# Attention on one core: VectorE's work dealt anew among its 16 maxima, routed rows normalised one step later and transposed in another bank

## The chip, the cores and the metric

The kernel runs on one core of a Trainium2 chip. The metric is the device time of one launch in microseconds (us); lower is better. The engines are TensorE (PE for its matmuls, PEld for its weight loads), VectorE (DVE), ScalarE (ACT), GpSimd (POOL) and SyncE (SP), each with its own in-order queue, tied together by semaphores.

## The reference, cut to what matters

16 sequences of 256 tokens, 128 features, pass six residual layers: routed experts, attention with rotary angles and a causal mask, routed experts twice, attention without a mask but with a norm of each head, routed experts.

```python
x = x + 0.5 * L0_ffn(layernorm(x))        # top 2 of 8 experts, capacity, gelu
x = x + L0_attn(layernorm(x))             # 16 heads of 8, rotary, decay, causal
x = x + 0.5 * L0_ffn(layernorm(x))
x = x + 0.5 * L1_ffn(layernorm(x))        # top 2 of 8 experts, silu
x = x + L1_attn(layernorm(x))             # 16 heads of 8, q, k, v normed per head
x = x + 0.5 * L1_ffn(layernorm(x))
# an attention: softmax(q k^T / sqrt(8) + bias) v, then @ Wo
# a router: logits = layernorm(x) @ W[128, 8]; the two largest; a place in the expert's queue
```

## The kernel before, in words

`attention_stage` runs twice: the first time with `causal` true, the second time with it false. In each, a software pipeline goes over the 16 sequences. Step s works on several of them at once: it adds the expert results into sequence s+3 (`dve_add_one`, L268) and takes its norm's statistics; it transposes and projects s+2 (L1472, L1480, `project_out` L1043); it splits queries and keys of s+1 into bf16 parts (`split_a`, `split_b`, `split_c`) and transposes them (`operands`, L1510); it makes the scores of s (L1531, bank pair psS) and their row maxima (`unit_max`, L1072); it makes the exponentials of s-1 (scores again, L1568, into psE; `unit_exp` on ACT, L1388) and weighs the values (L1592, psV); it divides, projects and adds the result of s-2 to the tokens (`divide`, `output` L1622 and L1626, `residual` L1113) and takes the router's norm of them; and it routes s-3: `routed_tiles` (transposes, L407), `logits` (L417), `choose`, `pe_P` (L465 to L469), `number`, and the scatter of rows by POOL (L542).

A step has 16 units of scores. psS has two buffers, so TensorE may start the scores of unit n+2 only when VectorE has taken the maximum of unit n; psE has two as well, freed by ACT's exponential. TensorE's queue is in order: scores n+2, exponent scores n+1, then what `step` puts at unit n. VectorE's queue is in order too: `step` names by hand what stands between one maximum and the next.

At the end of a step VectorE takes `max_rows` (L1078, L1079), copies the last operand to KT (L1093), copies half of the queries with their maxima to QM (L1086; ACT copies the other half, L1371), copies oT (L1099), and, before, normalised the routed rows of s-2 into `a_route_out` (`dve_norm`: the ids, L339, then two times L342). TensorE meanwhile makes the queries' transposes (L1550), the first scores of the next step, and then the transposes of those rows (L407) into bank psA, ahead of the first exponent scores.

POOL has in a step: in the second attention `scale_heads` (L973, L977, L981) and `scale_values` (L989); `left_of_a`, `left_of_b` (L997, L1001); the two `pool_rstd` (L332); the scatter; `rotate` (first attention) or `refine` (second).

## Time and profile before

| | |
|---|---|
| median of 3 runs | 1872.27 us (1866.45 to 1875.46) |
| profiled execution | 1875.89 us, of which the span of the instructions is 1873.9 us |
| busy, share of the span | PE 72%, DVE 60%, ACT 38%, POOL 47% |
| granted TensorE clock, mean | 0.843 of full |
| first attention, middle steps | 343.9 to 637.4 us from the span's start |
| second attention, middle steps | 1227.9 to 1571.7 us |

The page averages over ten stages with different limits, so it is read by stage: which engine idles in the middle steps of each attention, before which line, and what ended that idle time. "Idle before" is the time that an engine stood still ahead of a group of instructions; the engine and line behind it is what released it.

### The profile page before, as it was taken

To read this page: it belongs to the slowest core of one execution; us is meant where nothing else is said; L and a number is where in the kernel's file an instruction comes from. 1 tells how busy PE (TensorE), PEld (TensorE's weight loads), DVE (VectorE), ACT (ScalarE), POOL (GpSimd) and SP (SyncE) were. 2 spreads that over 40 slices of the span, in tenths; PEclk is the share of its full clock that TensorE was granted. 3 is DMA by queue.
4 is the path that set the end of the run, shared out by engine and by line. 5 is a ranking of instruction groups with operands and counts; after the bars stand their busy time and mean duration, and the time that the engine had idled before them with its cause. 6 is when DMAs were issued, how large, how long until landed. Compare 5 with 4: busy or idle time off the path is not lost. (4 is left out here: it accounts for less than half of the span.)

```text
span 1873.9 us, 34599 instructions
## 1 busy us (share of the span) xinstructions
PE 1343.1 (72%) x10630; PEld 870.9 (46%) x10630; DVE 1124.0 (60%) x4074; ACT 704.9 (38%) x1370; POOL 876.5 (47%) x1148
## 2 busy tenths in 40 slices
PE   3359939989988857982348854777778778848980
PEld 2249914444444437982237741333333333327770
DVE  6622256887887642228844436877777877544445
ACT  1112225666666522220012212655555555412220
POOL 5745534454444333555745653343434353125550
PEclk9999967999999977995569985887777787759995
DMA  9212216442000001223237650000000000026664
GB/s 301 91 51 70 70 42 161 114 120 70 22 17 11 13 18 55 71 62 96 63 108 203 201 161 23 12 13 18 17 17 17 11 12 8 11 65 189 194 182 142
DMA packets 105370, 146.31 MB, mean 78 GB/s; under 512 B 14192, under 2 KB 84336, under 8 KB 105264
## 3 DMA queue, kind: packets, MB, share of 16 engines
q1 hardware_dynamic: 85824, 107.07, 20.9%
q0 software_dynamic: 17408, 35.82, 5.6%
q10 hardware_dynamic: 2032, 2.10, 0.4%
q8 instruction: 56, 0.92, 0.2%
q14 instruction: 50, 0.41, 0.1%
HBM read 80.53 MB, written 64.40 MB: 77 GB/s over the span
## 5 line engine op out<-in xcount | busy, mean ns | idle before, releaser
L1388 ACT ACTIVATE a_PT<-a_psE 128x512 f32<-128x512 f32 (+1 forms) x512 | 273.1, 545 | 249.4 <-PE a_psE L1568 235.3
L1072 DVE TENSOR_REDUCE a_mx<-a_psS 128x2 f32<-128x512 f32 (+1 forms) x512 | 309.0, 617 | 42.3 <-PE a_psS L1531 39.4
L1531 PE MATMUL a_psS<-a_KT,a_QT 54*128 54x256 bf16 (+1 forms) x1024 | 197.6, 294 | 71.3 <-DVE a_mx L1072 54.0
L1568 PE MATMUL a_psE<-a_QM,a_KT 56*128 56x256 bf16 (+1 forms) x1024 | 199.5, 291 | 2.4 <-ACT a_QM L1371 0.9
L1930 PE MATMUL e_psH<-e_rowsT,e_w 128*128 128x256 f32 x640 | 164.5, 402 | 40.6 <-DVE e_rowsT L1970 24.0
L2009 POOL DMA_INDIRECT slots_y<-e_y,e_ids x160 | 155.2, 970 | 46.6 <-issue 25.8
L1592 PE MATMUL a_psV<-a_PT,a_vx 128*32 128x256 f32 (+1 forms) x2048 | 173.2, 409 | 2.4 <-ACT a_PT L1388 2.4
L1961 ACT ACTIVATE e_sg<-e_psH,e_w 128x256 f32<-128x256 f32 x160 | 67.1, 470 | 230.8 <-PE e_psH L1930 158.6
L1531 PEld LDWEIGHTS a_psS<-a_KT,a_QT 54*128 54x128 bf16 x1024 | 59.9, 99 | 196.7 <-issue 112.5
L1930 PEld LDWEIGHTS e_psH<-e_rowsT,e_w 128*128 128x128 f32 x640 | 120.2, 198 | 64.5 <-DVE e_rowsT L1970 26.3
L1844 POOL DMA_INDIRECT slots_y<-e_y,e_ids x128 | 124.3, 971 | 48.3 <-POOL e_ids L1842 28.8
L1808 ACT ACTIVATE e_hT<-e_psH 128x1024 f32<-128x1024 f32 x64 | 65.5, 1024 | 181.8 <-PE e_psH L1780 181.8
L1780 PE MATMUL e_psH<-e_rowsT,kept_w 128*128 128x256 f32 x512 | 126.7, 392 | 2.2 <-DVE e_rowsT L1825 2.2
L1789 PE MATMUL e_psY<-kept_w,e_hT 128*128 128x128 f32 x1024 | 124.5, 275 | 0.0
L1789 PEld LDWEIGHTS e_psY<-kept_w,e_hT 128*128 128x128 f32 x1024 | 119.5, 192 | 0.1
L1970 DVE COPY e_rowsT<-e_psT 128x256 f32<-128x256 f32 x80 | 33.9, 424 | 126.3 <-PE e_psT L1923 73.6
L1780 PEld LDWEIGHTS e_psH<-e_rowsT,kept_w 128*128 128x128 f32 x512 | 95.6, 197 | 14.7 <-DVE e_rowsT L1825 3.7
L1001 POOL TENSOR_TENSOR a_left<-a_left,a_ext 128x512 f32<-128x512 f32 x32 | 37.1, 1158 | 133.1 <-DVE a_ext L1061 133.1
L997 POOL TENSOR_TENSOR a_left<-a_qk,a_ext 128x512 f32<-128x512 f32 x32 | 37.0, 1157 | 120.4 <-DVE a_ext L1057 120.4
L1939 PE MATMUL e_psY<-e_w,e_hT 128*128 128x128 f32 x640 | 86.7, 279 | 1.9 <-DVE e_hT L1975 1.9
L1825 DVE COPY e_rowsT<-e_psT 128x256 f32<-128x256 f32 x64 | 27.2, 425 | 99.6 <-PE e_psT L1772 99.6
L540 POOL TENSOR_TENSOR a_rows<-a_rows,no_rows 128x4 int32<-128x4 int32 x32 | 6.3, 197 | 170.7 <-DVE a_rows L530 170.7
(344 smaller groups left out, 3039.7 us busy)
## 6 DMA issues: line engine op xcount, KB each, us to landing
e_w<-in_pack SPq DMA_DIRECT2D x80, 450.0 KB
slots_x<-tail SPq DMA_DIRECT2D x8, 2193.0 KB
e_rows<-slots_x SPq DMA_DIRECT2D x80, 129.0 KB
e_rows<-spans_x SPq DMA_DIRECT2D x64, 129.0 KB
a_got<-slots_y SPq DMA_DIRECT2D x32, 256.0 KB
t_got<-slots_y SPq DMA_DIRECT2D x32, 256.0 KB
slots_y<-e_y,e_ids POOLq DMA_INDIRECT x288
spans_x<-tail SPq DMA_DIRECT2D x4, 1032.0 KB, 9.7
```

The source lines that it names most:

```text
L1072: nc.vector.tensor_reduce(mx[u][:, t, 4 * g + r:4 * g + r + 3:2], psS[c % 2][:, :, 0:cols], AX, ALU.max).then_inc(s_max, 1)
L1388: nc.scalar.activation(PT[:, c % 4, :, q0:SEQ], psE[c % 2][:, :, q0:SEQ], ACT.Exp).then_inc(s_e, 1)
L1531: ins = nc.tensor.matmul(psS[c % 2][:, hh, 0:cols], QT[u][64 * r:64 * r + MAXR, k, t * P:(t + 1) * P], KT[u][64 * r:64 * r + MAXR, k, 0:co ...
L1568: ins = nc.tensor.matmul(psE[c % 2][:, hh, q0:SEQ], KT[u][64 * r:64 * r + MAXR + 2, k, kt * P:(kt + 1) * P], QM[64 * r:64 * r + MAXR + 2, ...
L1592: last = nc.tensor.matmul(psV[g // 2][32 * quad:32 * quad + 32, g % 2, q0:SEQ], vx[u][:, kt, head, :], PT[:, c % 4, hh, q0:SEQ], start=(kt ...
L1780: last = nc.tensor.matmul(psH[j % 2][:, c, :], w[:, j // KEPT_TILES, c * P:(c + 1) * P], rowsT[:, j % 2, :], start=True, stop=True)
L1789: last = nc.tensor.matmul(psY[j % 2][:, s * D:(s + 1) * D], hT[:, j % 2, c, s * P:(s + 1) * P], w[:, j // KEPT_TILES, UP + c * D:UP + (c + ...
L1844: pool.indirect_dma_start(slots_out, bass.IndirectOffsetOnAxis(ap=ids[:, j % U, s:s + 1].bitcast(U32), axis=0), y[:, j % U, s, :], None).t ...
L1930: last = nc.tensor.matmul(psH[u % 2][:, c, :], w[:, u, c * P:(c + 1) * P], rowsT[:, u % 2, :], start=True, stop=True)
L1939: last = nc.tensor.matmul(psY[u % 2][:, s * D:(s + 1) * D], hT[:, u % 2, c, s * P:(s + 1) * P], w[:, u, DOWN0 + c * D:DOWN0 + (c + 1) * D] ...
L1961: ins = nc.scalar.activation(sg[:, u % 2, c, :], psH[u % 2][:, c, :], ACT.Silu, bias=w[:, u, B1 + c:B1 + c + 1])
L2009: pool.indirect_dma_start(slots_out, bass.IndirectOffsetOnAxis(ap=ids[:, u, s:s + 1].bitcast(U32), axis=0), y[:, u, s, :], None).then_inc( ...
```

## The change

The diff moves work in `attention_stage` and adds none to the data path:

- The two `tensor_scalar` that normalise the routed rows (`dve_rows`) leave the end of the step and stand in the next one, behind the first and the second maximum. The copy of their ids (`dve_ids`) stands behind maximum 10.
- Their transposes go from the top of TensorE's step, into psA, to unit 2, into psD. Logits and prefix counts get their own columns of psD (`psL`, `psP`), and a semaphore `s_xr` says that the residual has left psD.
- VectorE's other work is spread differently over the intervals between maxima: all of `choose` behind maximum 7, `number` behind 9 to 11, the attention norm's statistics from behind 6 and 7 to behind 13 and 14, and the router norm's statistics from behind 12 to behind 14.
- On TensorE `tiles`, `back`, `divided` come one unit earlier, `logits` and `pe_P` two later.
- On ACT the copies follow; `operands_out` 0 and 1 come earlier among the exponentials, `heads_log` and `heads_rsqrt` later.
- On POOL `rotate` goes ahead of the scatter, `pool_rstd` of s+3 behind it in the second attention.

```diff
@@ Norm, Route
-    def dve_apply(self, dve, b, u, w=None):
...
+    def dve_ids(self, b, w):
         self.nc.vector.tensor_copy(self.out[:, w, :, :, D].bitcast(I32), self.keep.ids[:, bass.ds(b * TPB, TPB), :])
+    def dve_rows(self, dve, b, u, w, t):
+        if t == 0:
+            wait(dve, self.s_rstd, b + 1)
+        x = self.keep.x[:, bass.ds(b * TPB + t, 1), :]
+        ins = self.nc.vector.tensor_scalar(
+            self.out[:, w, t, :, 0:D], x.to_broadcast([P, TOPK, D]),
+            self.mv[:, u, t, 0:1], self.rstd[:, u, t:t + 1], ALU.subtract, ALU.mult)
+        if t == TPB - 1:
+            ins.then_inc(self.s_out, 1)
@@ attention_stage
+        s_xr = sem("residual")
+        psL, psP = psD[:, 256:384], psD[:, 384:512]
@@ POOL step
+                if has(s + 2) and causal:
+                    rotate(s + 2, u)
+                if has(s - 3) and not causal:
+                    route.pool_scatter(pool, chain, s - 3, v)
                 if has(s + 3):
                     norm.pool_rstd(pool, s + 3, v)
-                if has(s - 3):
-                    route.pool_scatter(pool, chain, s - 3, v)
                 if has(s - 2):
                     route.norm.pool_rstd(pool, s - 2, u)
-                if has(s + 2) and causal:
-                    rotate(s + 2, u)
+                if has(s - 3) and causal:
+                    route.pool_scatter(pool, chain, s - 3, v)
@@ VectorE step
                 maxima(0, 1)
+                rows(0)
+                maxima(1, 2)
+                rows(1)
...
+                maxima(7, 8)
+                for n in range(5):
+                    do(choose, n)
+                maxima(8, 9)
...
                 if has(s - 2):
                     residual(s - 2)
-                    route.norm.dve_stats(dve, link, s - 2, u)
+                maxima(13, 14)
+                if has(s - 2):
+                    link.sync()
+                    dve.sem_inc(s_xr, 1)
+                do(stats, 0)
                 if has(s + 2) and not causal:
                     head_var(s + 2, u)
-                maxima(13, 16)
+                do(stats, 1)
+                maxima(14, 15)
+                if has(s - 2):
+                    route.norm.dve_stats(dve, link, s - 2, u)
+                do(stats, 2)
+                maxima(15, 16)
...
-                if has(s - 2):
-                    route.dve_norm(dve, s - 2, u, u)
@@ ACT step
-                exps(13, 14)
+                exps(11, 12)
+                if has(s + 3):
+                    tokens_out(s + 3, v)
+                exps(12, 13)
+                if has(s + 1):
+                    operands_out(s + 1, v, 0)
+                exps(13, 15)
+                if has(s + 1):
+                    operands_out(s + 1, v, 1)
+                if has(s + 2) and not causal:
+                    heads_log(s + 2)
+                exps(15, 16)
...
@@ TensorE
                 if n == 2:
+                    if has(b - 4):
+                        pe.wait_ge(route.s_A, b - 3)
                     if has(b - 3):
-                        pe.wait_ge(route.norm.s_var, b - 2)
+                        pe.wait_ge(s_xr, b - 2)
...
-                if has(s - 3):
-                    routed_tiles(s - 3, v)
...
-                    if n == 2 and has(s + 2):
+                    if n == 1 and has(s + 2):
                         tiles(s + 2, u)
-                    if n == 3 and has(s - 3):
-                        logits(s - 3, v)
-                    if n == 4 and has(s - 2):
+                    if n == 2 and has(s - 3):
+                        routed_tiles(s - 3, v)
+                    if n == 3 and has(s - 2):
                         back(s - 2, u, 1)
```

Three places in the order of instructions, all of the second attention around step 3. Line numbers of the changed kernel differ: L1085 is the maximum there, L344 the normalised rows, L1557 and L1595 the two kinds of scores, L416 the routed transposes. First VectorE, from the end of step 2 into step 3, before:

```order
L1078 TENSOR_SCALAR a_ext<-a_mx 128x2x16
L1079 SCALAR_TENSOR_TENSOR a_ext<-a_mx,a_ext 128x2x16
L1093 COPY a_KT<-a_psV 128x8x64
L1086 COPY a_QM<-a_psA 128x8x64
L1099 COPY a_oT<-a_psV 128x512
L339 COPY a_route_out<-ids 128x4
L342 TENSOR_SCALAR a_route_out<-x_res,a_route_mv,a_route_rstd 128x2x128 x2
L219 ISA
L1072 TENSOR_REDUCE a_mx<-a_psS 128x2
L259 COPY a_gate_b<-gates 128x4
L268 SCALAR_TENSOR_TENSOR x_res<-a_got,a_gate_b,x_res 128x128
L1072 TENSOR_REDUCE a_mx<-a_psS 128x2 x2
```

The same place, changed:

```order
L1106 COPY a_KT<-a_psV 128x8x64
L1099 COPY a_QM<-a_psA 128x8x64
L1112 COPY a_oT<-a_psV 128x512
L219 ISA
L1085 TENSOR_REDUCE a_mx<-a_psS 128x2
L344 TENSOR_SCALAR a_route_out<-x_res,a_route_mv,a_route_rstd 128x2x128
L1085 TENSOR_REDUCE a_mx<-a_psS 128x2
L344 TENSOR_SCALAR a_route_out<-x_res,a_route_mv,a_route_rstd 128x2x128
L1085 TENSOR_REDUCE a_mx<-a_psS 128x2
L1119 RECIPROCAL a_den<-a_psV 128x16
L1120 TENSOR_TENSOR a_o<-a_psV,a_den 128x128
```

Three instructions between the copy of oT and the first maximum are gone from there; two of them stand behind the first two maxima, and the gate and the first addition have gone further down. Next, TensorE at the same place, before:

```order
L1550 MATMUL a_psA<-a_identb,a_ext 128x128 x8
L1550 MATMUL a_psD<-a_identb,a_ext 128x128 x8
L1531 MATMUL a_psS<-a_KT,a_QT 128x256 x4
L407 MATMUL a_psA<-ident,a_route_out 128x128 x2
L1568 MATMUL a_psE<-a_QM,a_KT 128x256 x2
L1531 MATMUL a_psS<-a_KT,a_QT 128x256
```

And changed:

```order
L1577 MATMUL a_psD<-a_identb,a_ext 128x128 x8
L1557 MATMUL a_psS<-a_KT,a_QT 128x256 x4
L1595 MATMUL a_psE<-a_QM,a_KT 128x256 x2
L1557 MATMUL a_psS<-a_KT,a_QT 128x256
L1595 MATMUL a_psE<-a_QM,a_KT 128x256
```

The transposes of the routed rows no longer stand between the first scores and the first exponent scores. Last, VectorE in the tail of step 3, from the residual to the last maximum, before:

```order
L1113 TENSOR_TENSOR x_res<-a_psD,x_res 128x256
L312 BN_STATS a_route_stats<-x_res 128x6 x2
L317 BN_AGGR a_route_mv<-a_route_stats 128x2 x2
L321 TENSOR_SCALAR a_route_vare<-a_route_mv 128x2
L1050 TENSOR_REDUCE a_hv<-a_pt 128x96
L1052 TENSOR_SCALAR a_hv<-a_hv 128x96
L1072 TENSOR_REDUCE a_mx<-a_psS 128x2 x3
```

And changed:

```order
L1126 TENSOR_TENSOR x_res<-a_psD,x_res 128x256
L1085 TENSOR_REDUCE a_mx<-a_psS 128x2
L312 BN_STATS a_attn_stats<-x_res 128x6 x2
L1063 TENSOR_REDUCE a_hv<-a_pt 128x96
L1065 TENSOR_SCALAR a_hv<-a_hv 128x96
L317 BN_AGGR a_attn_mv<-a_attn_stats 128x2 x2
L1085 TENSOR_REDUCE a_mx<-a_psS 128x2
L312 BN_STATS a_route_stats<-x_res 128x6 x2
L317 BN_AGGR a_route_mv<-a_route_stats 128x2 x2
L321 TENSOR_SCALAR a_route_vare<-a_route_mv 128x2
L321 TENSOR_SCALAR a_attn_vare<-a_attn_mv 128x2
L1085 TENSOR_REDUCE a_mx<-a_psS 128x2
```

A maximum now follows the residual at once, the other two come between the statistics, and the attention norm's statistics have joined this stretch.

## Rows read from the trace of the kernel before

**Rows 1.** Windows, middle steps: busy of PE, PEld, DVE, ACT, POOL, then PE clock.
```profile
343.90:637.40 293.50, 263.02 (x2879) 134.67 (x2878) 231.52 (x807) 188.37 (x402) 142.25 (x177) 0.99 0.19 50
1227.90:1571.70 343.80, 269.09 (x2311) 128.09 (x2311) 258.95 (x760) 192.45 (x376) 147.61 (x188) 0.78 0.05 15
```

**Rows 2.** Groups of lines on PE, second attention, middle steps: busy, mean ns, idle before.
```profile
L1531 PE MATMUL a_psS<-a_KT,a_QT 54*128 54x256 bf16 x352 | 78.6, 335 | 51.3 <-DVE a_mx L1072 39.9 <-issue 11.0 <-ACT a_PT L1388 0.4
...
L407 PE MATMUL a_psA<-ident,a_route_out 128*128 128x128 f32 x22 | 4.9, 305 | 21.1 <-DVE a_route_out L342 21.1
```

**Rows 3.** First attention: a group on PE, what ended L407's idle time, one output (timeline).
```profile
L1523 PE MATMUL a_psS<-a_masks,a_identb 128*128 128x256 bf16 x192 | 51.7, 279 | 9.6 <-DVE a_mx L1072 8.6
...
  DVE a_route_out L342: 10.0, 11
...
535.43 0.71 PE L1626 MATMUL a_psD<-a_par,a_onT 128*128 128x128 f32 x4
```

**Rows 4.** Timeline of all engines where one step of the second attention begins.
```profile
1421.77 1.01 ACT L1371 COPY a_QM<-a_psD 128x1024 bf16<-128x1024 bf16 x1 [0.71 <-PE a_psD L1550]
1422.31 0.71 DVE L339 COPY a_route_out<-ids 128x4 int32 x1
1422.93 1.12 DVE L342 TENSOR_SCALAR a_route_out<-x_res,a_route_mv,a_route_rstd 128x256 f32 x2
...
1423.97 0.68 DVE L1072 TENSOR_REDUCE a_mx<-a_psS 128x2 f32<-128x512 f32 x1
...
1424.20 0.41 PE L407 MATMUL a_psA<-ident,a_route_out 128*128 128x128 f32 x2 [2.14 <-DVE a_route_out L342]
...
1424.54 0.56 PE L1568 MATMUL a_psE<-a_QM,a_KT 56*128 56x256 bf16 x3
```

**Rows 5.** Timeline, the rest of the same step: PE.
```profile
1433.94 0.28 PE L1531 MATMUL a_psS<-a_KT,a_QT 54*128 54x256 bf16 x1 [1.89 <-DVE a_mx L1072]
...
1440.54 0.39 PE L1531 MATMUL a_psS<-a_KT,a_QT 54*128 54x256 bf16 x1 [0.58 <-DVE a_mx L1072]
...
1443.10 1.06 PE L1626 MATMUL a_psD<-a_par,a_onT 128*128 128x128 f32 x4
...
1447.58 0.28 PE L1531 MATMUL a_psS<-a_KT,a_QT 54*128 54x256 bf16 x1 [1.32 <-DVE a_mx L1072]
```

**Rows 6.** Groups of lines on DVE, second attention, middle steps.
```profile
L1072 DVE TENSOR_REDUCE a_mx<-a_psS 128x2 f32<-128x512 f32 x177 | 117.7, 682 | 4.5 <-PE a_psS L1531 4.4
L268 DVE SCALAR_TENSOR_TENSOR x_res<-a_got,a_gate_b,x_res 128x128 f32 (+1 forms) x40 | 19.0, 476 | 2.2 <-DVE a_gate_b L259 2.1
L1043 DVE SCALAR_TENSOR_TENSOR a_pr<-a_psA,a_attn_rstd,a_par 128x384 f32<-128x384 f32 x22 | 13.6, 618 | 33.4 <-PE a_psA L1480 33.4
L342 DVE TENSOR_SCALAR a_route_out<-x_res,a_route_mv,a_route_rstd 128x256 f32 (+1 forms) x22 | 12.1, 590 | 0.0
...
L1057 DVE CAST a_ext<-a_qk 128x512 bf16<-128x512 f32 x11 | 4.6, 420 | 0.0
...
L443 DVE MATCH_VALUE_LOAD a_top_i<-a_top,a_lg 128x8 f32 x22 | 1.7, 77 | 0.0
```

**Rows 7.** Timeline, first attention: POOL and DVE on SBUF at the same moment.
```profile
523.05 1.16 POOL L997 TENSOR_TENSOR a_left<-a_qk,a_ext 128x512 f32<-128x512 f32 x1 [3.39 <-DVE a_ext L1057]
523.22 1.13 DVE L268 SCALAR_TENSOR_TENSOR x_res<-a_got,a_gate_b,x_res 128x128 f32 x1
```

**Rows 8.** Windows over one whole step of the second attention: PE busy, granted clock.
```profile
1418.20:1424.60 6.40, 4.21 (x57) 1.00 0.00 0
1424.60:1428.00 3.40, 3.40 (x27) 0.51 0.00 0
1428.00:1434.80 6.80, 4.91 (x52) 1.00 0.12 39
1434.80:1445.10 10.30, 9.49 (x63) 0.50 0.04 13
1445.10:1448.70 3.60, 2.27 (x32) 1.00 0.11 37
```

138 lines of the change are left out of this document (59 added, 79 removed).

## The prediction

> **What bounds it now.** I read the windows of the two attentions first, then which waits TensorE has in them, and last the timeline of one step. In the windows, 12 steps of the first take 293.5 us, 24.5 each, and 11 of the second take 343.8, 31.3 each; the granted clock is 0.99 of full in the first and 0.78 in the second [rows 1]. In the first TensorE is busy 263.0 of 293.5: it is the bound, with 2.5 us of gaps a step. In the second it is busy 269.1 of 343.8 and VectorE 259.0: 24.5 and 23.5 us a step out of 31.3. Neither is full. They wait for one another in turn: TensorE stood 39.9 us for maxima and 21.1 for the routed rows, 5.5 us a step [rows 2], and VectorE 33.4 us for the projections [rows 6].
>
> One step shows the places. At its start TensorE has made the first scores by 1422.06 (2.14 before 1424.20) and then waits for the rows, because VectorE copies ids and normalises until 1424.05; the exponent scores behind them in its queue could have started when ACT's half of QM was there, at 1422.78, and start at 1424.54 [rows 4]. VectorE's own first maximum begins at 1423.97 although its scores were ready two us before. Later come stalls of 1.89 us before one unit's scores (VectorE is in a long interval with a projection, a division and part of `choose`) and of 1.32 us in the tail (statistics and `head_var` stand between the residual and maximum 13) [rows 5]. In the first attention the same places cost 10.0 us in 12 steps for the rows and 8.6 for maxima, 1.6 a step [rows 3].
>
> **The change, part by part.** The sum is made against the profiled execution, 1875.9 us, which is 0.2% above the median of the runs shown, 1872.3; I take the difference over to the median.
>
> *Start of a step, second attention.* The copy of the ids (0.71) and two normalisations (1.12) leave VectorE's path to the first maximum, and the transposes (0.41) leave TensorE's path to the exponent scores [rows 4]. Exponent scores can start at 1422.78 in place of 1424.54: 1.76 us. The maximum starts when the copy of oT ends, 1.6 earlier. What is late next is ACT's copy of QM, which bounds this start whatever VectorE does: 0.7 us of TensorE's wait stay. I take 1.75.
>
> *From the first maximum to the end of `output`.* Before: 1424.65 to 1444.16, 19.5 us [rows 4, 5]. After, `output` needs maximum 10, and from the first to the tenth VectorE has 10 maxima (6.82), two normalisations (1.18), four additions (1.90), two projections (1.24) and 21 smaller operations between 0.42 and 0.08 us, 4.3 together: 15.5 us by their means, with those two as the first and last of their kind [rows 6]. The 41 groups of this view, laid end to end, make 26.8 us a step where VectorE is busy 23.5 [rows 1], since neighbours overlap; in that ratio 15.5 becomes 13.6, and with small gaps between dependent ones 14.2. Behind maximum 10 follow scores, value matmuls and `output`, which at the lower clock took 3.6 us, from 1440.54 to 1444.16 [rows 5]; I take 2.9, as part of it may run at the higher. Together 17.1. For collisions with POOL I add 0.3, giving 17.4, so 2.1 us less than before. Taken at nothing: TensorE's shifted `tiles`, `back`, `divided`, `logits`, `pe_P`, since each stands behind scores whose maximum comes after the VectorE work it waits for; and the new waits on `s_xr` and `s_A`, which are signalled before TensorE reaches the third operand at unit 14.
>
> *Tail.* The attention norm's statistics, some 0.9 us, come into it, and the 1.32 stall goes. `max_rows` ends about as late as before, and ACT's three operand copies, queued among the last exponentials, end where they did. I take nothing, with 0.9 either way. Were ACT's cover gone, the 0.9 would be paid.
>
> *Given back.* VectorE cannot run without a wait through 16 units with two score buffers: it waited 3.0 us a step for projections alone [rows 6], and a TensorE at half clock brings them late. I keep 0.7 of the gain back. So 1.75 + 2.1 - 0.7 = 3.15 us a step, 11 steps: 35. The last two steps have the router's part but not all of the rest: 1.75 each, 3.5.
>
> *First attention.* TensorE is the bound at the higher clock. The exponent scores start 0.5 earlier, as ACT's half of QM already bounds them more closely there, and of the maxima's 0.7 us a step some 0.2 comes back; lower bound nothing, upper the 1.6 us of [rows 3]. 0.7 in 13 steps: 9. POOL's `rotate` and scatter change places with no one waiting.
>
> *Ends.* In each attention's last steps nothing covers the normalisation: 1.5 us lost in all.
>
> Sum: 35 + 3.5 + 9 - 1.5 = 46 us; 1876 becomes 1830, and the median 1872 becomes **1826**.
>
> **Rivals.**
>
> *The rows meet POOL* (0.08). Where POOL and VectorE both work on SBUF, an addition, 0.48 us in the mean [rows 6], takes 1.13 and ends just after POOL's instruction, which began first [rows 7]. The normalised rows now stand where POOL runs `scale_heads`, pieces of up to 1.3 us; their mean of 590 ns shows they already meet such pieces [rows 6], and so most of this is in the sum. Were both blocked for a whole piece, the step would gain 1.9 in place of 3.15, the sum be 32 and the time 1840. The Trainium skill (SBUF — State Buffer, section on the two separate sides) says that GpSimd and certain VectorE instructions share a port pair as an exclusive lock, and that the loser fully blocks; by that rule the blocked case is the one to expect, and the trace agrees on the addition.
>
> *The clock comes up* (0.18). In the step of [rows 8] the clock is down from 1424.6 to 1428.0 and from 1434.8 to 1445.1, and each fall follows one of the two longest stalls, 2.14 and 1.89; the 1.32 is not followed by one. Both long stalls go. TensorE's 24.3 us are 11.4 at full and 12.9 at half clock; the same four matmuls of `output` take 1.06 us at half [rows 5] and 0.71 at full [rows 3], 1.5 times as long, so all of it at full would be 20 us. VectorE's 23.5 would be the bound, a step near 26.6, 4.7 us less: 52 + 3.5 + 12 - 1.5 = 66, or 1806. Against it: the wait for QM, then two more for the first maxima, stand close together at the start. The Trainium skill (TensorE: Matmul & The Clock Gate, Part 1) says the throttled state is the default and activity releases it, which favours this rival; that falls follow stalls is what the trace shows too.
>
> *Only the start of the step is won* (0.17). The intervals are level but the same work, and VectorE meets a slow TensorE in each: what the middle gives is lost to waits for projections and the output. Then 1.2 us in 13 steps and 4 in the first attention: 20 us, 1852.
>
> *Nothing comes* (0.08). ACT's chain of exponentials and copies sets the step: the exponent scores start earlier and wait at the fourth value buffer. Against it: ACT is busy 192 of 344 us [rows 1]. 1866 to 1876.
>
> *Slower, by the clock* (0.09). With no long stall but a small one everywhere, the clock could stay down: TensorE's work at half clock throughout is 11.4 x 1.5 + 12.9 = 30.0 us a step, and with the waits at the start (0.7), in the tail for ACT's copies and for a late maximum, some 3 as an estimate, 33, 1.7 more than now: 11 x 1.7 less 9 from the first attention is 10 us more, 1882. It decides once about nine tenths of the step run at half clock, against 0.45 now [rows 8]. For it: VectorE becomes the bound. Against it: the clock came up in stretches where TensorE had no stall, and half clock itself takes the stalls away.
>
> **How the numbers follow.** Forecast as summed, 1810 to 1845: 0.40. With the five rivals the cases give faster 0.83 (0.40 + 0.08 + 0.18 + 0.17), within 0.5% 0.08, slower 0.09; 0.5%, 9 us, is about what a measurement of this kernel can tell from no change. The range reaches over the forecast, most of the clock rival and the lower gain: 1798 to 1860.
>
> **What would show it.** Right: no idle time ahead of the routed transposes; the wait of the exponent scores at a step's start for QM, about 0.7 us; the 1.89 and 1.32 stalls gone and L1072's counterpart ending under 25 us of TensorE's idle time in 11 steps; steps near 28.1 in the second attention and 23.8 in the first. Wrong: steps of 31 with the same idle time spread over more places; normalised rows at over a us each; a clock mean under 0.7 there.

## The result and the profile after

The changed kernel takes 1912.93 us (median of 10 runs, 1897.89 to 1919.28); the kernel before takes 1873.19 beside it. The ratio is 1.0199, 95% interval 1.0168 to 1.0230: 2% slower, where I had forecast 2.5% faster. The profiled execution has a span of 1910.5 us. Page of the changed kernel, TensorE's share and the granted clock in 40 slices:

```profile
PE 1352.3 (71%) x10630; PEld 880.8 (46%) x10630; DVE 1137.6 (60%) x4074; ACT 706.0 (37%) x1370; POOL 876.9 (46%) x1148
...
PEclk9999957988888887599655999579899889959995
```

Windows of the changed kernel over the same steps as [rows 1], 12 of the first attention and 11 of the second (busy PE, PEld, DVE, ACT, POOL, then clock, DMA share, GB/s):

```profile
352.50:712.90 360.40, 293.51 (x2861) 148.50 (x2859) 246.49 (x807) 190.78 (x402) 136.35 (x169) 0.87 0.16 41
1306.90:1613.80 306.90, 240.88 (x2289) 118.04 (x2290) 254.99 (x759) 188.52 (x372) 147.59 (x187) 0.90 0.06 17
```

The two attentions went opposite ways. The second takes 306.9 us for 343.8, 27.9 a step for 31.3: what was forecast (28.1). The first takes 360.4 for 293.5, 30.0 a step for 24.5, where 23.8 was forecast. From the first `max_rows` of an attention to its last, all 15 intervals, the first lost 75.9 us (357.2 to 433.1) and the second won 43.6 (443.0 to 399.4).

*Second attention.* Its groups on TensorE and VectorE (busy, mean ns, idle before and what ended it):

```profile
L1595 PE MATMUL a_psE<-a_QM,a_KT 56*128 56x256 bf16 x352 | 69.5, 288 | 34.0 <-ACT a_PT L1410 15.2 <-issue 12.9 <-ACT a_QM L1393 4.2
...
L1557 PE MATMUL a_psS<-a_KT,a_QT 54*128 54x256 bf16 x352 | 66.1, 287 | 29.6 <-DVE a_mx L1085 27.3 <-ACT a_PT L1410 1.3
...
L416 PE MATMUL a_psD<-ident,a_route_out 128*128 128x128 f32 x22 | 5.9, 358 | 0.0
```

```profile
L1085 DVE TENSOR_REDUCE a_mx<-a_psS 128x2 f32<-128x512 f32 x176 | 119.8, 682 | 0.4 <-remote 0.2
L344 DVE TENSOR_SCALAR a_route_out<-x_res,a_route_mv,a_route_rstd 128x256 f32 (+1 forms) x22 | 20.0, 910 | 0.0
...
L1056 DVE SCALAR_TENSOR_TENSOR a_pr<-a_psA,a_attn_rstd,a_par 128x384 f32<-128x384 f32 x22 | 13.4, 610 | 1.6 <-PE a_psA L1504 1.6
```

The 21.1 us of idle time ahead of the routed transposes are 0.0, and those ahead of the scores 29.6 for 51.3 [rows 2]. VectorE's wait for projections is 1.6 for 33.4 and its wait for maxima 0.4 [rows 6]: VectorE, idle 84.8 us in the window before, is idle 51.9 now. The new waits of the exponent scores in this window, up to 3.2 us, follow the scatter of the routed rows (four indirect transfers in a row by GpSimd, here 1357.3 to 1362.2) at the turn of a step:

```profile
1359.94 0.62 PE L1536 MATMUL a_psV<-a_identb,a_ext 128*128 128x128 bf16 x8
...
1363.08 1.01 ACT L1386 COPY a_QT<-a_psV 128x1024 bf16<-128x1024 bf16 x1 [3.19 <-remote]
...
1364.64 0.39 PE L1595 MATMUL a_psE<-a_QM,a_KT 56*128 56x256 bf16 x2 [3.21 <-ACT a_PT L1410]
```

TensorE's transposes end at 1360.56 by the record, and ScalarE, idle, takes them up 2.5 us later. The first attention shows the same thing, larger.

*First attention.* The same view there:

```profile
L1587 PE MATMUL a_psE<-a_masks,a_identb 128*128 128x256 bf16 x191 | 59.5, 312 | 42.7 <-issue 17.8 <-ACT a_QM L1393 15.8 <-ACT a_PT L1410 5.6
...
L1549 PE MATMUL a_psS<-a_masks,a_identb 128*128 128x256 bf16 x192 | 57.0, 307 | 23.9 <-DVE a_mx L1085 23.8
```

The wait for maxima is 23.9 us for 9.6 [rows 3], and 42.7 stand ahead of the exponents' masks, L1587: 15.8 are put down to the copy of the queries, L1393, and 17.8 to no release that the profile shows. The timeline of the changed kernel at the start of one step in the first attention shows that wait:

```profile
565.09 1.06 POOL L551 DMA_INDIRECT spans_x<-a_route_out,a_rows  x1 [0.29 <-POOL a_rows L549]
...
565.76 0.62 PE L1577 MATMUL a_psA<-a_identb,a_ext 128*128 128x128 bf16 x8
...
566.22 0.61 PE L1577 MATMUL a_psD<-a_identb,a_ext 128*128 128x128 bf16 x8
...
566.98 0.28 PE L1557 MATMUL a_psS<-a_KT,a_QT 54*128 54x128 bf16 x4
...
567.98 0.69 DVE L1099 COPY a_QM<-a_psA 128x512 uint32<-128x512 uint32 x1 [1.77 <-PE a_psD L1577]
...
568.97 0.96 POOL L551 DMA_INDIRECT spans_x<-a_route_out,a_rows  x1 [0.30 <-issue]
569.57 1.01 ACT L1393 COPY a_QM<-a_psD 128x1024 bf16<-128x1024 bf16 x1 [3.42 <-remote]
...
570.84 0.39 PE L1587 MATMUL a_psE<-a_masks,a_identb 128*128 128x256 bf16 x1 [3.57 <-ACT a_QM L1393]
570.97 0.42 DVE L1085 TENSOR_REDUCE a_mx<-a_psS 128x2 f32<-128x256 f32 x1 [1.70 <-remote]
```

TensorE's transposes of the queries end, as its records have it, at 566.4 and 566.8 and the first scores at 567.3. VectorE takes up the first at 567.98, ScalarE the second at 569.57, VectorE the scores at 570.97: 1.6, 2.7 and 3.7 us after those ends. The engines were free, but for VectorE's two copies until 569.26 ahead of the scores; 1.7 of the 3.7 are idle. The work that comes late ended within the four indirect transfers by which GpSimd scatters the routed rows, 565.09 to 569.93, and the last of it is taken up 1.0 us behind them. Where the scatter stood before, some 7 us ahead of a step's end, the kernel before shows a smaller form of it (timeline, the step ending at 541 us):

```profile
537.07 0.27 PE L1531 MATMUL a_psS<-a_KT,a_QT 54*128 54x256 bf16 x1
537.07 0.27 PE L1568 MATMUL a_psE<-a_QM,a_KT 56*128 56x256 bf16 x1
...
537.66 0.60 ACT L1388 ACTIVATE a_PT<-a_psE 128x512 f32<-128x512 f32 x1 [2.28 <-PE a_psE L1568]
537.72 0.69 DVE L1072 TENSOR_REDUCE a_mx<-a_psS 128x2 f32<-128x512 f32 x1
...
538.91 0.27 PE L1531 MATMUL a_psS<-a_KT,a_QT 54*128 54x256 bf16 x1
...
539.88 1.29 DVE L1072 TENSOR_REDUCE a_mx<-a_psS 128x2 f32<-128x512 f32 x2 [1.47 <-PE a_psS L1531]
```

The row at 539.88 holds two maxima. The first is that of the scores that ended at 537.34; VectorE was free from 538.41, so it stood idle for 1.47 us beside scores that were ready by the record. The second is that of the scores that ended at 539.18. The semaphore records of both traces, matched in order to the 256 units of the first attention (two records are missing before and one after), say the same of all steps. Away from a scatter the signal of a unit's scores comes 0.01 us after their end in the median (204 signals before, 232 after; none over 0.05). From the third microsecond of a scatter until 1 us behind it, it comes up to 2.57 us late before and up to 3.71 after. VectorE's and ScalarE's own signals in those same microseconds come 0.01 us after their instructions wherever there is a record; some are missing there (from a scatter's start until 1 us behind it, in the kernel before, 8 of 60 for VectorE's maxima and 20 of 49 for ScalarE's exponentials). So TensorE's results come late; nothing shows the same of the others'.

*`rotate`.* The other long wait in these steps, 1.36 us ahead of the scores' masks in most of them, stands where `rotate` now runs. VectorE's groups of the changed kernel, first attention:

```profile
L498 DVE SCALAR_TENSOR_TENSOR a_before_sum<-a_before,meet 128x16 f32<-128x16 f32 x12 | 8.1, 672 | 0.0
L337 DVE COPY a_route_out<-ids 128x4 int32 (+1 forms) x12 | 8.0, 670 | 0.0
...
L539 DVE CAST a_rows<-a_rows_f 128x4 int32<-128x4 f32 x12 | 6.6, 548 | 0.4
```

```profile
554.68 0.76 POOL L961 TENSOR_TENSOR a_pt<-a_pr,a_cosn 128x256 f32<-128x256 f32 x1
554.75 0.72 DVE L498 SCALAR_TENSOR_TENSOR a_before_sum<-a_before,meet 128x16 f32<-128x16 f32 x1
...
556.31 0.28 PE L1549 MATMUL a_psS<-a_masks,a_identb 128*128 128x256 bf16 x1 [1.36 <-DVE a_mx L1085]
```

Three operations of 4 or 16 elements a partition take 0.55 to 0.67 us each; L498 begins just behind an instruction of `rotate` and ends with it.

### The profile page after: what moved, and what is told of

Read it like the earlier page. It is cut to its first block and busy times, and to the rows that moved or that the text cites. A ratio compares the mean times of both kernels' runs of the same rounds, so it can differ in the third digit from the quotient of the medians.

```text
span 1910.5 us, 34573 instructions
## 1 busy us (share of the span) xinstructions
PE 1352.3 (71%) x10630; PEld 880.8 (46%) x10630; DVE 1137.6 (60%) x4074; ACT 706.0 (37%) x1370; POOL 876.9 (46%) x1148
## 5 line engine op out<-in xcount | busy, mean ns | idle before, releaser
L1085 DVE TENSOR_REDUCE a_mx<-a_psS 128x2 f32<-128x512 f32 (+1 forms) x512 | 311.8, 616 | 40.7 <-PE a_psS L1557 24.4
L1595 PE MATMUL a_psE<-a_QM,a_KT 56*128 56x256 bf16 (+1 forms) x1024 | 197.8, 284 | 42.3 <-ACT a_PT L1410 17.8
L1557 PE MATMUL a_psS<-a_KT,a_QT 54*128 54x256 bf16 (+1 forms) x1024 | 187.9, 282 | 45.5 <-DVE a_mx L1085 40.2
L1949 PEld LDWEIGHTS e_psH<-e_rowsT,e_w 128*128 128x128 f32 x640 | 119.3, 196 | 63.5 <-DVE e_rowsT L1989 24.8
L1557 PEld LDWEIGHTS a_psS<-a_KT,a_QT 54*128 54x128 bf16 x1024 | 56.0, 97 | 165.1 <-issue 75.3
L1587 PE MATMUL a_psE<-a_masks,a_identb 128*128 128x256 bf16 x256 | 79.7, 312 | 50.5 <-issue 19.9
L1549 PE MATMUL a_psS<-a_masks,a_identb 128*128 128x256 bf16 x256 | 76.6, 310 | 29.6 <-DVE a_mx L1085 28.9
L1844 DVE COPY e_rowsT<-e_psT 128x256 f32<-128x256 f32 x64 | 27.2, 425 | 102.7 <-PE e_psT L1791 102.7
```

The lines of the kernel that those rows point to most:

```text
L1085: nc.vector.tensor_reduce(mx[u][:, t, 4 * g + r:4 * g + r + 3:2], psS[c % 2][:, :, 0:cols], AX, ALU.max).then_inc(s_max, 1)
L1557: ins = nc.tensor.matmul(psS[c % 2][:, hh, 0:cols], QT[u][64 * r:64 * r + MAXR, k, t * P:(t + 1) * P], KT[u][64 * r:64 * r + MAXR, k, 0:co ...
L1587: nc.tensor.matmul(psE[c % 2][:, :, kt * P:(kt + 1) * P], identb[:, :], masks[:, 1, :].unsqueeze(1).to_broadcast([P, 2, P]), start=True, s ...
L1595: ins = nc.tensor.matmul(psE[c % 2][:, hh, q0:SEQ], KT[u][64 * r:64 * r + MAXR + 2, k, kt * P:(kt + 1) * P], QM[64 * r:64 * r + MAXR + 2, ...
L1949: last = nc.tensor.matmul(psH[u % 2][:, c, :], w[:, u, c * P:(c + 1) * P], rowsT[:, u % 2, :], start=True, stop=True)
```

## The experiments

Theory A: the place of the scatter makes the first attention long. Theory B: the place of `rotate` does. Theory C: the new order of VectorE, ScalarE and TensorE costs there. "Steps" are the 12 and the 11 of the windows above, from each run's profile; ratios are to the kernel before, beside it on the same chip. The stages between the attentions take 498 to 524 us in these profiles, the expert stage among them 139 to 149 in kernels that do not differ there, so the parts are read from the steps and the whole from the ratio. Steps of the same attention code repeat within 0.4 us in the first attention (before and e4) and within 1.3 in the second (27.7 to 29.0). e9, e10, e12, e13, e14 and e18 leave out the routed rows of the first attention or store them in fixed places: their output is another, the expert stage behind takes other rows too, and their ratios are not to be set against the others.

| | ratio (95% interval) | first, us a step | second |
|---|---|---|---|
| before | 1 | 24.5 | 31.3 |
| changed | 1.020 (1.017 to 1.023) | 30.0 | 27.9 |
| e1 scatter early, `rotate` last | 1.000 (0.997 to 1.002) | 27.6 | 27.8 |
| e2 `rotate`, scatter, roots | 1.004 (1.001 to 1.007) | 27.2 | 27.8 |
| e3 before, GpSimd as changed | 1.041 (1.034 to 1.048) | 30.1 | 30.8 |
| e4 first as before, second as changed | 0.977 (0.972 to 0.981) | 24.1 | 28.5 |
| e5 scatter mid-step, first | 1.017 (1.010 to 1.024) | 29.9 | 27.9 |
| e6 scatter mid-step, both | 1.042 (1.038 to 1.046) | 29.8 | 31.2 |
| e7 before, scatter mid-step | 1.024 (1.020 to 1.029) | 27.1 | 31.1 |
| e8 as e4, scatter mid-step in the first | 0.996 (0.994 to 0.999) | 27.7 | 28.1 |
| e9 changed, no scatter in the first | 0.983 (0.977 to 0.988) | 25.3 | 28.2 |
| e10 before, no scatter in the first | 0.993 (0.989 to 0.996) | 23.8 | 30.7 |
| e11 changed, scatters spread in the first | 0.989 (0.983 to 0.995) | 25.6 | 28.2 |
| e12 changed, rows stored by SyncE | 0.986 (0.980 to 0.991) | 25.4 | 27.7 |
| e13 as e9, `rotate` last | 0.967 (0.961 to 0.974) | 23.8 | 28.1 |
| e14 as e9, operand copies later | 0.975 (0.967 to 0.984) | 24.8 | 27.7 |
| e15 as e4, scatters spread in the first | 0.978 (0.971 to 0.986) | 24.3 | 28.2 |
| e16 as e15, spread in the second too | 0.974 (0.967 to 0.981) | 24.3 | 27.9 |
| e17 changed, only GpSimd mended | 0.974 (0.970 to 0.978) | 23.8 | 28.9 |
| e18 changed, plain transfers by GpSimd | 0.988 (0.982 to 0.994) | 25.5 | 29.0 |

**GpSimd's order alone, undone and done (e1 to e4).** e1 and e2 reorder the changed kernel's GpSimd step in the first attention, e3 gives that step as changed to the kernel before, e4 puts the two kernels' attentions together.

```diff
@@ e1, POOL step, first attention
+                if has(s - 3):
+                    route.pool_scatter(pool, chain, s - 3, v)
                 if has(s + 3):
                     norm.pool_rstd(pool, s + 3, v)
                 if has(s - 2):
                     route.norm.pool_rstd(pool, s - 2, u)
+                if has(s + 2) and causal:
+                    rotate(s + 2, u)
@@ e2: rotate, pool_scatter, the two pool_rstd
@@ e3: kernel before with rotate ahead of pool_rstd(s + 3), pool_scatter last
```

> The changed kernel with GpSimd's step in the first attention in this order: scatter of the routed rows, the two reciprocal roots, and `rotate` last, as it stood before up to one place. Theory A (the scatter, which in the changed kernel runs over the start of a step beside the copies of the queries, holds the other engines up there, 2.6 to 4.2 us a step): the first attention's steps come back from 30.7 to 24 to 26 us, the second keeps its 27.9, and the time is about 1913 - 13 x 5.5 = 1840 us. Theory B (`rotate` in the middle of the step collides with VectorE's work): the same move takes that away too, 1850 to 1865. Theory C (the order on ScalarE and VectorE, not GpSimd's, makes the first attention's steps long): steps stay over 29 us, 1895 to 1915.

> The changed kernel with GpSimd's order in the first attention `rotate`, scatter, the two reciprocal roots: `rotate` stays in the middle of the step as in the changed kernel, the scatter no longer waits for the attention's variance and should end before the step does. Theory A (the scatter's place): about as the kernel with the scatter early, 1840 to 1855 us, no wait over 1.5 us ahead of the exponents' first masks. Theory B (`rotate`'s place): little better than the changed kernel, 1890 to 1913, steps of 29 us or more. Theory C (ScalarE's and VectorE's order): 1895 to 1915.

> The kernel before with only GpSimd's order of the first attention changed, to that of the changed kernel: `rotate` ahead, the scatter last. Theory A: the scatter now stands over the start of a step here too, steps grow from 24.4 to 28 or more, the time is 1873 + 13 x 3.5 = 1918 us or above (1900 to 1940). Theory B (`rotate` mid-step): 1 to 2 us a step, 1885 to 1900. Theory C: the order on GpSimd costs nothing by itself, 1865 to 1880.

> The first attention exactly as before, the second exactly as changed. All theories: the second attention's gain stands alone, its steps fall from 31.2 to about 27.9 us, and the first's stay at 24.4: 1873 - 45 = 1828 us, 1820 to 1840. If the second attention's gain hung on something that the first hands over (the clock's state, the spans), it would be above 1850.

e3 settles the direction: GpSimd's order, alone, makes the kernel before 4.1% slower and its first attention as long as the changed kernel's, 30.1 us a step. Its window and one start of a step (VectorE's copy waits 4.18 us for transposes that end, by the record, at 524.95):

```profile
344.40:706.10 361.70, 308.24 (x2864) 149.61 (x2862) 222.99 (x807) 195.77 (x403) 137.28 (x169) 0.81 0.16 40
```

```profile
524.34 0.61 PE L1512 MATMUL a_psV<-a_identb,a_ext 128*128 128x128 bf16 x8
...
526.26 0.96 POOL L542 DMA_INDIRECT spans_x<-a_route_out,a_rows  x1 [0.30 <-issue]
...
528.04 0.69 DVE L1095 COPY a_KT<-a_psV 128x512 uint32<-128x512 uint32 x1 [4.18 <-remote]
```

e4 shows the second attention's gain by itself, 2.3%. But e1 and e2 brought back only half of the first attention, 27.6 and 27.2 us a step where theory A had 24 to 26. In both the scatter begins some 6.4 us ahead of `max_rows`, where it begins 6.6 to 7.1 ahead in the kernel before, and GpSimd's order in e1 is nearly the old one. One difference shows in the trace: who waits for TensorE there. ScalarE's first copy of an operand, before and in e1 (12 steps each):

```profile
L1364 ACT COPY a_QT<-a_psV 128x1024 bf16<-128x1024 bf16 x12 | 12.1, 1009 | 4.9 <-PE a_psA L1510 4.9
```

```profile
L1384 ACT COPY a_QT<-a_psV 128x1024 bf16<-128x1024 bf16 x12 | 12.1, 1012 | 39.2 <-remote 21.2 <-PE a_psA L1534 18.0
```

The change has moved this copy ahead among the exponentials, so that ScalarE now stands waiting for transposes while a scatter runs: 2.0 to 4.3 us a step in e1.

**The scatter in the middle (e5 to e8).** If only the start of a step mattered, the middle would be a good place.

```diff
@@ e5, POOL step, behind left_of_b (first attention; e6 both; e7, e8 in the kernel before's step)
+                if has(s - 4) and causal:
+                    route.pool_scatter(pool, chain, s - 4, u)
@@ and no pool_scatter(s - 3) but for the last sequence
```

> The changed kernel with one move: in the first attention the scatter of a batch is issued a step later, right after GpSimd's `left_of_b` (behind the fourth to seventh maximum), so that it runs in the middle of a step, far from both the end with its operands and the start with the queries' copies. Theory A (TensorE's results reach the others late while a scatter's rows move, and this costs where a single chain of handovers stands): nothing single stands there, the first attention's steps fall from 30.7 to 24.5 to 26 us and the time to 1913 - 13 x 5.5 = 1840 us, better than with the scatter 6 us ahead of the step's end. Theory C (what was left after the scatter was early, some 3 us a step over 24.4, comes from VectorE's and ScalarE's new order, not from the scatter): steps stay at 27.5 to 28, about 1870 us on the scale of 1873 for the kernel before.

> The same move in both attentions of the changed kernel. Theory A: in the second attention the scatter stands 5 to 6 us ahead of the step's end in the changed kernel, and ends beside the operands' transposes; moved to the middle it gives back up to 1 us a step there too, 10 us under the kernel with the move in the first alone. Against it: the scatter holds GpSimd for 4.84 us at a place where `refine` and the scaling of heads may be waited for; if so, the second attention's steps grow from 27.9 to 29 or more and this kernel is 10 us or more slower than the one with the move in the first alone.

> The kernel before with the scatter issued a step later, right after `left_of_b`, in both attentions. Theory A: maxima in the second half of a scatter start 0.7 us late in the kernel before; away from the step's end this is free: 0 to 0.7 us a step, ratio 0.99 to 1.0. Theory B (GpSimd's load in the middle collides with VectorE's): slower, ratio 1.0 to 1.01. Theory C: no change.

> The first attention of the kernel before, but with its scatter a step later after `left_of_b`; the second attention as changed, untouched. Against the kernel with the first attention quite as before (ratio 0.977): theory A 0 to 10 us better, ratio 0.970 to 0.977; if the scatter in the middle costs there, above 0.98.

All four missed what theory A expected. In e5 and e7 the other forecasts missed too; e6 and e8 came out as the case against said. A scatter in one piece behind `left_of_b` lengthens the first attention's steps by 2.6 us even in the kernel before (e7). In the second it costs 3.3 us a step in the changed kernel (e6, 31.2 for 27.9) and nothing in the kernel before (e7, 31.1 for 31.3). One group of VectorE and one of TensorE in e5's first attention:

```profile
L337 DVE COPY a_route_out<-ids 128x4 int32 (+1 forms) x12 | 3.0, 253 | 17.9 <-DMA spans_x<-a_route_out,a_rows 17.9
```

```profile
L1551 PE MATMUL a_psS<-a_masks,a_identb 128*128 128x256 bf16 x192 | 55.3, 298 | 57.3 <-DVE a_mx L1087 52.5 <-issue 4.3
```

In three steps the ids of a later sequence wait for the scatter to land, 17.9 us together. And TensorE waits 57.3 us for maxima where it was 23.9, with a stall of 2.3 to 4.4 us in eleven of the twelve steps: VectorE takes the scores late, and TensorE, with two score buffers, waits for that in turn. In e7 it is the first operation on TensorE's prefix counts that waits 3.0 to 4.4 us in seven of the twelve steps; in e10, below, which has no scatter, it waits 0.6 to 1.2. So the delay is not special to the start of a step. These waits fit the reading that it is lost wherever the next engine waits for TensorE, and that the kernel before had its scatter where VectorE and ScalarE still had work in hand.

**Without the scatter, in pieces, by another queue (e9 to e12).**

```diff
@@ e9 (changed), e10 (before): pool_scatter in the first attention (the edit of the expert stage is left out here)
+        if self.idle:
+            pool.sem_inc(self.s_scat[w], 16 * TPB * TOPK)
+            return
@@ e11: transfer 0 behind rotate; in the next step 1 behind left_of_a, 2 and 3 behind left_of_b
@@ e12: as e9, but SyncE stores the rows
+                    for k in range(TPB * TOPK):
+                        sp.dma_start(slots_out[b * SEQ * TOPK + k * P:b * SEQ * TOPK + (k + 1) * P, :],
+                                     route.norm.out[:, b % 2, k // TOPK, k % TOPK, :])...
```

> The changed kernel without the four scatters of each batch in the first attention (its routed rows are not stored; so that the expert stage behind it reads defined rows it takes others, and writes none of its results back in their places: the output is another). Theory A (while a scatter's rows move, TensorE's results reach the other engines 0.2 to 3.7 us late, and that is what makes the changed kernel's first attention long): steps of the first attention fall from 30.7 to 25 us or less, waits ahead of the queries' copies go to under 0.3 us, and the time is about 1913 - 13 x 6 = 1835 us. Theory C (the new order of the engines costs by itself): the stalls at the start of a step go, but steps stay at 27 us or more, 1860 us or more.

> The kernel before without the same scatters (output as in the kernel above: routed rows not stored in the first attention). Theory A: a scatter costs about 1 us a step here; steps 23.4 to 24.2 instead of 24.4, ratio 0.99 to 1.0. The difference between this kernel and the changed one without scatters is what the new order is worth with the scatter's effect taken out: my prediction had it at 0.7 us a step in the first attention and 3.15 in the second, 46 us in all.

> The changed kernel with the first attention's four scatters of a batch issued apart: the first one behind `rotate`, before the reciprocal roots, the second in the next step behind `left_of_a`, the last two behind `left_of_b`. Theory A in the form `each scatter delays TensorE's results by up to 1 us, added up only where they stand together`: no stall over 1.5 us, steps 26 to 27.5, 1860 to 1875 us. In the form `the delay of a scatter is lost wherever it stands`: steps stay near 29 to 30, 1895 to 1915.

> The changed kernel with the same rows of the first attention stored by four plain transfers of SyncE's queue a batch in place of GpSimd's indirect ones, at the same time in the step (they go to fixed places, so the output is another, as in the kernels without scatters). If the bytes moving delay TensorE's results: as the changed kernel, steps 30 us. If it is GpSimd's software-made descriptors: as the kernel without scatters, within 0.5 us a step.

Windows of e9 and of e10:

```profile
349.00:652.70 303.70, 265.13 (x2860) 139.03 (x2859) 242.75 (x806) 188.77 (x402) 92.84 (x125) 0.97 0.16 39
```

```profile
344.60:630.30 285.70, 260.90 (x2864) 134.31 (x2862) 235.58 (x806) 191.67 (x403) 94.64 (x128) 0.97 0.16 40
```

The scatter costs the changed kernel 4.7 us a step (30.0 to 25.3) and the kernel before 0.65. Half of the 4.7 is TensorE's busy time, 265.1 us for 293.5 in 12 steps, at a clock of 0.97 for 0.87; the rest is its waits. e12 stores the same bytes by SyncE's queue and stands at 25.4: moving the rows is not what costs. (Its transfers do not run at the start of a step, as I had written, but begin some 5 us ahead of its end, beside the operands' transposes; there the scatter in one piece costs 1.9 us a step with `rotate` mid-step, e2 against e9, and 3.8 with `rotate` last, e1 against e13, below.) e11 shows that the four transfers cost little apart, 0.3 us a step. And 1.5 us a step between e9 and e10 are still not the scatter's.

**`rotate` and ScalarE's copies (e13, e14).**

```diff
@@ e13: as e9, and in POOL's step rotate(s + 2, u) last
@@ e14: as e9, ACT step, first attention
-                exps(12, 13); operands_out(s + 1, v, 0); exps(13, 15); operands_out(s + 1, v, 1); exps(15, 16)
+                exps(12, 14); operands_out(s + 1, v, 0); exps(14, 16); operands_out(s + 1, v, 1)
```

> The changed kernel without scatters in the first attention (routed rows not stored, as in the earlier kernel of that kind; output another), and with `rotate` last on GpSimd there. Theory B (`rotate` beside VectorE's lump of ids and row numbers slows its short operations, which gives the 1.36 us wait ahead of the scores' masks each step): that wait falls under 0.7 us, the steps from 25.8 to 24.5 to 25 us, 10 us less in all. Against it (the lump is too long by itself, or `rotate` is slowed by the start of the step as much): steps 25.5 to 26.5.

> The changed kernel without scatters in the first attention (output another, as above), and with ScalarE's copies of the first two operands there one exponent later, as in the kernel before. If these copies ahead of the last exponents make VectorE wait 1.0 to 1.8 us for the last operand at a step's start and TensorE 0.5 us for an exponent: steps 25.0 to 25.4 from 25.8. If not: 25.6 to 26.4, since the transposes of the last operand wait for the first copy and now come later.

e13 stands at 23.8 us a step, which is e10, the kernel before without its scatter. Its window, and the three operations again (there L500, L337, L541):

```profile
348.40:633.70 285.30, 256.10 (x2861) 135.97 (x2859) 232.04 (x807) 188.73 (x402) 97.01 (x131) 1.00 0.17 42
```

```profile
L541 DVE CAST a_rows<-a_rows_f 128x4 int32<-128x4 f32 x12 | 2.0, 170 | 0.4
...
L500 DVE SCALAR_TENSOR_TENSOR a_before_sum<-a_before,meet 128x16 f32<-128x16 f32 x12 | 2.0, 169 | 0.0
L337 DVE COPY a_route_out<-ids 128x4 int32 (+1 forms) x12 | 2.0, 165 | 0.0
```

672, 670 and 546 ns (L500, L337, L541 in e9) have become 169, 165 and 170, together 1.4 us a step, and the wait ahead of the scores' masks falls from 1.36 to 0.81 us. I had expected 24.5 to 25; with the scatter out, `rotate`'s place costs the whole 1.5. Beside a scatter in one piece moving it back wins nothing (e1 27.6, e2 27.2), so the costs of the two do not simply add. The price: beside the start of a step `rotate` lengthens the normalised rows, 628 ns for 406 each, which nobody waits for. The Trainium skill (SBUF — State Buffer, section on the two separate sides) describes an exclusive lock between GpSimd and VectorE operations in a two-port mode or with two SBUF inputs, held for the whole instruction. Three operations that last about as long as the `rotate` instruction beside them are of that kind; that it is this lock no run here shows. e14's 0.5 us a step is of the size expected of it, but e13 has the copies where the changed kernel has them and no loss is left there. So the new order of the other engines costs nothing by itself. Together with a scatter in one piece it does: at much the same place that scatter costs 0.65 us a step in the old order (before against e10) and 3.8 in the new one (e1 against e13).

**Mended (e15 to e17), and what in the scatter delays (e18).**

```diff
@@ e17: changed kernel, POOL step only, both attentions
+                if has(s - 4):
+                    route.pool_scatter(pool, chain, s - 4, u, 1, 2)    # between left_of_a and left_of_b
...
+                if has(s - 4):
+                    route.pool_scatter(pool, chain, s - 4, u, 2, 4)    # behind left_of_b
+                if has(s - 3):
+                    route.pool_scatter(pool, chain, s - 3, v, 0, 1)
                 # the two pool_rstd
+                if has(s + 2) and causal:
+                    rotate(s + 2, u)
@@ e18: as e9, but four plain dma_start of the same rows, issued by POOL in the scatter's place
```

> First attention as in the kernel before, with its four scatters spread (the first at its old place, the second in the next step behind `left_of_a`, two behind `left_of_b`); second attention as changed. Without any scatter the first attention's steps are 23.9 us, with them in one lump 24.4; by `spread, each delays TensorE by up to 1 us where two units are ahead`: 23.6 to 24.4 us, ratio 0.972 to 0.978 (it was 0.977 with the lump). By `in the middle it costs most`, as with the whole scatter behind `left_of_b`: 25.5 or more, ratio above 0.985.

> As the kernel above, and the scatters spread in the changed second attention too. There the lump stands 6.5 us ahead of a step's end; if spreading pays as in the changed first attention, its steps fall from 27.9 to 27 us, ratio 0.970 or less. If GpSimd's work (heads scaled, values scaled) is waited for at the places where the single scatters now stand, steps grow to 28.5 or more, ratio above 0.982.

> The changed kernel with GpSimd's step alone mended: `rotate` last in the first attention, and in both attentions the scatters spread (first one at its place ahead of the reciprocal roots, the second in the next step behind `left_of_a`, two behind `left_of_b`). By the parts measured so far: first attention 24.0 to 24.6 us a step (23.8 without scatters and `rotate` last, 0.3 to 0.5 for the scatters spread), second 27.9: ratio 0.970 to 0.976. If `rotate` over the start of a step pushes the two scatters behind `left_of_b` against the ids' write, whose wait is then 1 us or more: first attention 25.5 or more, ratio above 0.98.

> The changed kernel with the four indirect transfers of a batch in the first attention replaced by four plain ones of the same bytes, issued by GpSimd at the same place (they go to fixed rows, so the output is another). If any transfer whose descriptors GpSimd makes holds TensorE's results back: steps of 29 to 30 us as in the changed kernel, and waits of 2.5 us and more ahead of the queries' copies. If the indices make it: 25.5 us a step as with no scatter or with SyncE's transfers.

e17 is the changed kernel with nothing but GpSimd's order touched: ratio 0.974 (0.970 to 0.978), as expected. Its second attention stands at 28.9 us a step where 27.9 was expected (e16, with the same second attention, has 27.9), and its first is the fastest here with the rows stored:

```profile
346.80:632.30 285.50, 256.23 (x2861) 135.96 (x2859) 229.56 (x806) 187.39 (x402) 142.35 (x177) 1.00 0.20 52
```

e4, e15, e16 and e17 beat the kernel before by 2.2 to 2.6%, and their intervals do not tell them apart. e18 moves the rows from GpSimd too, but without indices; the same place of a step in it:

```profile
508.97 2.33 POOL L554 DMA_DIRECT2D spans_x<-a_route_out  x4 [0.69 <-POOL a_rows L551]
...
509.39 0.62 PE L1585 MATMUL a_psA<-a_identb,a_ext 128*128 128x128 bf16 x8
509.84 0.61 PE L1585 MATMUL a_psD<-a_identb,a_ext 128*128 128x128 bf16 x8
510.05 0.69 DVE L1107 COPY a_QM<-a_psA 128x512 uint32<-128x512 uint32 x1 [0.22 <-PE a_psA L1585]
...
510.49 1.01 ACT L1401 COPY a_QM<-a_psD 128x1024 bf16<-128x1024 bf16 x1 [0.71 <-PE a_psD L1585]
```

The copies start as the transposes end. Four plain transfers occupy GpSimd for 2.33 us where four indirect ones take 4.84, and leave TensorE's results on time: no signal of a unit's scores comes more than 0.05 us late in e18's first attention. The plain transfers also write rows that lie one behind the other, the indirect ones rows far apart; whether it is the indices or the places that count, no run separates.

## Why the prediction was wrong, point by point

*The step that failed* is the last sentence on the first attention: "POOL's `rotate` and scatter change places with no one waiting", taken at nothing. GpSimd's order alone, put into the kernel before, makes its steps 5.7 us longer (e3). In the changed kernel the scatter costs 4.7 us a step (e9) and `rotate` 1.5 (e13); less the 0.65 that the scatter had cost before (e10), that is the whole of the 5.6 by which the steps grew, 67 us in 12 steps of the 75.9 us lost in all 15. This split holds for taking the scatter out first. With the scatter early and `rotate` last (e1) 3.1 of the 5.6 remain; in its trace ScalarE's copies, moved by the same change, wait for TensorE beside the scatter. No run moves these copies back with the scatter in place, so how much of the 3.1 is theirs stays open; it takes the spread scatter as well to undo the loss (e17). I looked for who waits for GpSimd's results, and found no one, rightly; I did not ask whom GpSimd disturbs while it runs. The trace of before had both signs: the idle 1.47 us ahead of the maximum at 539.88, which I had not looked for, and the collision of [rows 7], which I used only for the rows in the second attention.

*The rest of the sum* came out. With GpSimd's order mended the kernel is at 0.974 of before, where the forecast of 1826 us is 0.975. That the two totals meet so closely is in part luck: e17 also has the scatters spread, which the forecast did not have, its second attention gained 2.4 us a step in the profile where 3.15 was forecast, and its first is not shown to gain what was forecast. By terms:

- *Second attention, 3.15 us a step:* measured 3.35 in the changed kernel, 2.3 to 3.6 over the runs that have its second attention untouched. The parts are there as named: no idle time ahead of the routed transposes, 0.8 to 1.1 us left for QM (0.7 forecast), the 1.89 stall gone, though one of 1.1 us stands in most steps late in the middle, and new ones of 1.2 to 3.2 us stand at the turn of most steps, ahead of exponent scores (part of L1595's 34.0), behind the scatter as shown above. One sign did not hold: the idle time ahead of L1557, counterpart of L1531, is 29.6 us, not under 25. And I had counted waits only; of the 36.9 us won in the window 28.2 are TensorE's busy time, 240.9 for 269.1, with the clock at 0.90 for 0.78. From VectorE's side, on which I had made the middle's sum, it is waits: 32.9 us less idle. How the gain divides between start and middle no run here shows.
- *First attention, 0.7 us a step:* with the scatter out of both kernels and `rotate` last there is nothing, 23.8 and 23.8 (e13, e10). e17 has 23.8 where the old order has 24.5 (before) and 24.1 (the same code in e4), and 24.3 with the scatter spread (e15); what makes this small gain no run separates. For the new order this term of 9 us was too high.
- *Ends, 1.5 us lost:* not told apart. From the end of the first attention to the expert stage's first matmul it is 50.8 us before, 54.6 after and 43.6 in e17, where the last scatter too is spread.

*The rivals.* "The rows meet POOL" came half true: 910 ns each for 590, with the gain still 3.35 a step. "The clock comes up" was true of the second attention in part, and its step of 26.6 us was not reached; its sum had 12 us for the first attention without a working. "Slower, by the clock", my only case on the other side, had the wrong place and the wrong cause: it put the loss in the second attention, whose clock rose; in the first the clock fell to 0.87, behind waits that the scatter made, and e9 shows that without them it is 0.97. The range, 1798 to 1860, had no case of a loss in the first attention, since the move on GpSimd was priced at nothing from both sides without a row behind it. The trace held a number for it: signals up to 2.57 us late beside a scatter, which as an estimate is 2.5 us a step if nothing hides one of them, and more if several follow one another.

## What to carry to other kernels

A queue that nobody waits for can still be the costliest one to reorder: ask beside whom each of its instructions will run, and look in the trace for late takings (an engine that is free, an input that is ready, and a start a microsecond later) while it runs. Keep GpSimd's indirect transfers off stretches where TensorE hands over alone or where ScalarE or VectorE waits for it, and issue them one by one rather than in a row. Where a change moves several queues, try each queue's move alone first: e3 cost one run and would have shown it.

## What the runs showed of the hardware

- While GpSimd issues indirect transfers of 128 rows in a row (0.96 to 1.06 us each), what TensorE finishes reaches VectorE and ScalarE up to 3.7 us after the recorded end; the signals of VectorE and ScalarE that have a record there stay at 0.01 us. Plain transfers of the same bytes from GpSimd, at the same place, do not do it (e18, at most 0.05 us), nor did SyncE's (e12, at another place of the step); both wrote rows one behind the other. Whether TensorE itself runs late, its ends in the profile being modelled, or only its signals do, stays open. The Trainium skill (SBUF — State Buffer, section on the two separate sides) says that engine and DMA ports are disjoint and that TensorE, ScalarE and VectorE's own port pair never wait on anyone. That is said of ports; these runs show that what TensorE delivers can come late beside an indirect transfer all the same, and not by which path.
- In the first attention, spread over a step, the same four transfers cost 0.3 us of it (e11 against e9), 0.5 (e15 against e10) or nothing (e17 against e13). In one piece they cost 4.7 at the start (changed against e9); 6.4 to 7.1 us ahead of a step's end 0.65 in the old order of the other engines (before against e10) and 1.9 to 3.8 in the new (e2 against e9, e1 against e13); in the middle 3.3 in the old (e7 against e10) and 4.6 in the new (e5 against e9).
- Three VectorE operations of 4 to 16 elements a partition (a copy and a cast of int32, and a `scalar_tensor_tensor`) took 0.17 us alone and 0.55 to 0.67 beside `rotate`; the small ones between them, L496, L501 and L504, took 0.16 to 0.18 in the same stretch.
